# Feed-forward weights loaded and summed ahead of the rows of attention A, and row maxima sent out by two heads

**Profile.** The page is one execution under the profiler, slowest core; times in us unless marked ns, Lnnn a source line. Parts: engine busy times, 40 slices in busy tenths (PEclk is TensorE's granted clock), DMA queues, the critical chain, the costliest instruction groups (busy, mean ns, idle before and its releaser), DMA issues.

```text
span 312.2 us, 4706 instructions; the slowest of 8 cores (309.9 to 312.2 us)
## 1 busy us (share of the span) xinstructions
PE 259.7 (83%) x1609; PEld 217.4 (70%) x1609; DVE 212.5 (68%) x496; ACT 154.8 (50%) x311; POOL 140.0 (45%) x132
## 2 busy tenths in 40 slices
PE   7499760896988779889899899699996989899895
PEld 5378440653745658667789789598895989897774
DVE  7767970369633577984697876949789497766543
ACT  9501602354466315323696837448482684946242
POOL 9610100097000021975577739567594756452300
PEclk9679655699799999979999979899995999999998
DMA  6919996000000620341000400305012000000000
GB/s 172 282 56 124 117 122 133 2 5 3 0 4 0 186 85 0 79 152 41 0 2 1 143 10 0 120 1 149 4 45 74 2 0 3 0 0 2 0 2 35
DMA packets 7759, 16.83 MB, mean 54 GB/s; under 512 B 1272, under 2 KB 3832, under 8 KB 7736
## 3 DMA queue, kind: packets, MB, share of 16 engines
q1 hardware_dynamic: 6640, 14.90, 19.2%
q10 hardware_dynamic: 1096, 1.64, 4.6%
HBM read 13.06 MB, written 0.26 MB: 43 GB/s over the span
## 4 chain that ended last, share of the span: by engine, by line
PE 38%; DVE 26%; issue 11%; POOL 11%; DMA 7%; ACT 5%; SPq 1%; DVEq 0%; POOLq 0%; ACTq 0%
PE psum L1433 8%; DMA ffn_raw<-in_w 6%; PE psum L1096 6%; PE psum L1284 4%; PE psum L1459 3%; DVE attn L923 3%; PE psum L1185 3%; DVE kst L930 2%; PE psum L1202 2%; POOL ninv L443 2%; PE psum L1120 2%; DVE big_lo L881 2%; POOL kvinv L439 2%; PE psum L1165 2%; DVE qinv L945 1%
## 5 line engine op out<-in xcount | busy, mean ns | idle before, releaser
L794 DVE CUSTOM_DVE_ANT_0 xn<-psum,maskrow 128x512 f32<-128x512 f32 (+1 forms) x64 | 27.4, 487 | 20.5 <-PE psum L1165 20.1
L624 ACT ACTIVATE relu<-psum,bias,scale 128x256 f32<-128x256 f32 x64 | 31.8, 569 | 6.5 <-PE psum L1420 4.9
L400 POOL TENSOR_TENSOR w_lo<-w_raw,w_hi 128x512 fp32r<-128x512 f32 (+1 forms) x24 | 29.3, 1233 | 11.8 <-DVE w_hi L863 11.8
L1433 PE MATMUL psum<-attn,vsb 128*128 128x256 f32 x128 | 33.8, 413 | 0.0
L554 ACT ACTIVATE U<-psum 128x512 f32<-128x512 f32 (+1 forms) x48 | 22.2, 530 | 18.2 <-PE psum L1190 18.2
L923 DVE TENSOR_TENSOR attn<-relu 128x512 f32<-128x512 f32 x32 | 27.7, 869 | 4.1 <-ACT relu L624 4.0
L1185 PE MATMUL psum<-qs,ks 128*128 128x512 f32 (+1 forms) x64 | 19.2, 398 | 12.8 <-DMA qs<-mT 12.5
L1433 PEld LDWEIGHTS psum<-attn,vsb 128*128 128x128 f32 x128 | 25.9, 213 | 3.5
L435 POOL TENSOR_TENSOR kvinv<-kvss,expo 128x8 f32<-128x8 f32 x8 | 13.1, 1636 | 29.4 <-DVE kvss L970 29.4
L1165 PE MATMUL psum<-ks,qs 128*128 128x512 f32 (+1 forms) x64 | 21.0, 455 | 3.1 <-DVE mx L794 2.2
L1185 PEld LDWEIGHTS psum<-qs,ks 128*128 128x128 f32 x64 | 12.8, 221 | 14.9 <-DMA qs<-mT 13.6
(11 more groups left out here) (205 smaller groups left out, 779.6 us busy)
## 6 DMA issues: line engine op xcount, KB each, us to landing
w_raw<-in_wb SPq DMA_DIRECT2D x8, 896.0 KB, 5.8
ffn_raw<-in_w SPq DMA_DIRECT2D x3, 768.0 KB, 8.6
qs<-U SPq DMA_DIRECT2D x12, 128.0 KB, 10.8
ks<-U ACTq DMA_DIRECT2D x12, 128.0 KB, 12.4
qw_raw<-in_wq SPq DMA_DIRECT2D x4, 256.0 KB, 6.1
U<-in_wqk SPq DMA_DIRECT2D x2, 384.0 KB, 6.9
xres<-in_x SPq DMA_DIRECT2D x2, 256.0 KB, 3.0
U<-in_consts SPq DMA_DIRECT2D x2, 128.0 KB, 6.5
```

Of the source, the lines that this page charges most:

```text
L400: pool.tensor_tensor(w_lo[p % 2][:, at], w_raw[p % 2][:, at], w_hi[p % 2][:, at].bitcast(F32), ALU.subtract).then_inc(w_lo_set, 1)
L624: act.activation(relu[hh][:, j, :], bank[SIM_BANKS[j // 2]][:, (j % 2) * OWN:(j % 2 + 1) * OWN], ACT.Relu, bias=bias[p % 2][:, j, hh:hh + ...
L794: last = dve.tensor_tensor_reduce(masked[:, (3 * n + j) % 2, c:c + w], bank[to][:, c:c + w], maskrow[:, S - w:S], 1.0, -3.0e38, ALU.add, A ...
L1433: last = pe.matmul(bank[AGG_BANKS[hh]][:, 0:OWN], vsb[p % 2][:, j, hh, :], attn[hh][:, j, :], start=(j == 0), stop=(j == TB - 1))
```

**Old kernel.**

| what | value |
|---|---|
| time before, median of 3 | 314.04 us (313.8 to 314.5) |
| profiled execution, its own time | 313.96 us |
| its span, slowest core | 312.2 us (cores: 309.9 to 312.2) |
| busy in the span: TensorE, VectorE | 259.7 us (83%), 212.5 us (68%) |
| busy in the span: ScalarE, GpSimd | 154.8 us (50%), 140.0 us (45%) |
| 34.00 to 45.00 us: TensorE, VectorE busy; granted clock | 9.46 us, 10.46 us; 0.50 |
| 45.00 to 54.00 us: TensorE, VectorE busy; granted clock | 0.00 us, 0.27 us; 0.50 |
| 54.00 to 64.00 us: TensorE, VectorE busy; granted clock | 7.84 us, 4.45 us; 0.66 |

**Reference program.**

```python
q = concat([q_sem, rope(q_geo)]);  k = concat([k_sem, rope(k_geo)])   # 16 heads, 8 + 8 wide
scores = einsum('bhqd,bhkd->bhqk', q, k) / sqrt(16)
scores = where(causal, scores, finfo.min)
out = einsum('bhqk,bhkd->bhqd', softmax(scores), v) @ Wo.T
...
def quantize(w):                      # w1, w2: 704 x 256, w3: 256 x 704
    gamma = mean(abs(w))
    return clip(round(w / (gamma + 1e-8)), -1, 1)
```

**Modification.** The third feed-forward weight is issued with the other two, ahead of the rows. ScalarE splits the output weight and sums the first two weights before the rows and the third between the second and the third group; the total is formed on TensorE ahead of `scores1`. SyncE issues four of the six rows of each group, ScalarE two. Maxima go out after every two heads instead of four, in eight transfers, and `scores2` runs four heads behind instead of six; the negation is a subtraction from zero of two tensors instead of a product with a constant. The work around these (values, transposes, normalisation) is placed anew. TensorE gets ten products of ones between and behind the first transposes, and GpSimd pads the values later.

```diff
+PIECE = 2
+PIECES = H // PIECE
...
-        mx = sb("mx", [P, GH * TB])
-        m2 = sb("m2", [P, MROWS * GH * TB], F32R)
-        mT = sb("mT", [MROWS * GH * TB, P])
+        mx = sb("mx", [P, PIECE * TB])
+        m2 = sb("m2", [P, MROWS * PIECE * TB], F32R)
+        mT = sb("mT", [MROWS * PIECE * TB, P])
...
-        m_in = [sem(f"m_in{k}") for k in range(NG)]
+        m_in = [sem(f"m_in{q}") for q in range(PIECES)]
...
         STEPS = NG * GH
-        LAG = 6
+        LAG = 4
         STACKED = 6 * 16
...
-        def stack_rows(eng, g, s):
-
-            slots = ((0, 2), (1,)) if s == 0 else ((0, 1), (2,))
-            for a in range(2):
-                eng.wait_ge((pj_hi, pj_lo)[a], g + 1)
-                for slot in slots[a]:
-                    eng.dma_start((qs, ks)[s][slot * DH:(slot + 1) * DH, g, :, :].rearrange("p h t -> p (h t)").bitcast(F32),
-                                  parts[64 * s:64 * (s + 1), g, a]).then_inc(stack_in[g], 16)
+        def stack_row(eng, g, s, slot, a):
+
+            eng.dma_start((qs, ks)[s][slot * DH:(slot + 1) * DH, g, :, :].rearrange("p h t -> p (h t)").bitcast(F32),
+                          parts[64 * s:64 * (s + 1), g, a]).then_inc(stack_in[g], 16)
...
                          wo_a.rearrange("(k p) c -> p k c", p=P)).then_inc(woa_in, 16)
-            sp.wait_ge(ks_ones, 2)
+            sp.wait_ge(ks_warm, 1)
+            sp.wait_ge(ks_ones, 1)
             sp.wait_ge(qs_zero, 2)
...
             sp.dma_start(w12_raw[:, 1], w12[1].rearrange("(k p) f -> p k f", p=P)).then_inc(ffn_in[1], 16)
+            sp.dma_start(w3_raw, w3.rearrange("(f p) c -> p f c", p=P)).then_inc(ffn_in[2], 16)
             for g in range(NG):
-                stack_rows(sp, g, 0)
-            sp.dma_start(w3_raw, w3.rearrange("(f p) c -> p f c", p=P)).then_inc(ffn_in[2], 16)
+                sp.wait_ge(pj_hi, g + 1)
+                stack_row(sp, g, 0, 0, 0)
+                stack_row(sp, g, 0, 2, 0)
+                sp.wait_ge(pj_lo, g + 1)
+                stack_row(sp, g, 0, 1, 1)
+                stack_row(sp, g, 1, 2, 1)
             sp.dma_start(ls_sb[:, :, :], ls).then_inc(ls_in, 16)
...
                 pool.memset(of_groups(big_lo, k, SWAPPED, 0).bitcast(F32), 0.0).then_inc(wq_zero, 1)
-            pool.memset(vg[:, :, :, :], 0.0).then_inc(vg_pad, 1)
-            pool.wait_ge(vg_pad, 1)
-
-            pool.memset(vg[:, :, :, DH:DH + 1], 1.0).then_inc(vg_pad, 1)
             pool.memset(ks[:, 2:NG, :, :].bitcast(F32), 1.0).then_inc(ks_ones, 1)
...
                                    ALU.subtract).then_inc(wq_lo[0], 1)
+            pool.memset(vg[:, :, :, :], 0.0).then_inc(vg_pad, 1)
+            pool.wait_ge(vg_pad, 1)
+
+            pool.memset(vg[:, :, :, DH:DH + 1], 1.0).then_inc(vg_pad, 1)
             pool.wait_ge(wa_hi, 1)
...
+            act.wait_ge(woa_in, 16)
+            act.activation(woa_hi[:, :, :].rearrange("p k c -> p (k c)"), woa_raw, ACT.Copy).then_inc(wa_hi, 1)
+            for w in range(2):
+                sum_weights(w)
+
             for g in range(NG):
...
                 act.activation(parts[:, g, 0].bitcast(F32R), rot[:, g % 2, 1], ACT.Copy).then_inc(pj_hi, 1)
-                stack_rows(act, g, 1)
+                act.wait_ge(pj_hi, g + 1)
+                stack_row(act, g, 1, 1, 0)
+                stack_row(act, g, 1, 0, 0)
+                if g == 1:
+                    sum_weights(2)
             act.wait_ge(vg_pad, 2)
...
                                ACT.Copy).then_inc(v_out, 1)
-            act.wait_ge(woa_in, 16)
-            act.activation(woa_hi[:, :, :].rearrange("p k c -> p (k c)"), woa_raw, ACT.Copy).then_inc(wa_hi, 1)
-            for w in range(3):
-                sum_weights(w)
-
-            def max_out(k):
-                act.wait_ge(m_tr, k + 1)
-                if k >= 1:
-                    act.wait_ge(m_in[k - 1], 16)
-                act.activation(mT[:, :], bank[TR_BANK][0:MROWS * GH * TB, 0:P], ACT.Copy).then_inc(m_copied, 1)
-                act.wait_ge(m_copied, k + 1)
-                act.wait_ge(p1_red, 12 * (k + 1))
-                act.dma_start(qs[KROWS:KROWS + MROWS, k, :, :].rearrange("p h t -> p (h t)").bitcast(F32), mT[:, :]).then_inc(m_in[k], 16)
+            act.wait_ge(as_tot, 1)
+            act.activation(total[:, :], bank[TR_BANK][:, 0:3], ACT.Copy).then_inc(tot_out, 1)
+
+            def max_out(q):
+                k, g = divmod(PIECE * q, GH)
+                act.wait_ge(m_tr, q + 1)
+                if q >= 1:
+                    act.wait_ge(m_in[q - 1], 16)
+                act.activation(mT[:, :], bank[TR_BANK][0:MROWS * PIECE * TB, 0:P], ACT.Copy).then_inc(m_copied, 1)
+                act.wait_ge(m_copied, q + 1)
+                act.wait_ge(p1_red, 3 * PIECE * (q + 1))
+                act.dma_start(qs[KROWS:KROWS + MROWS, k, g:g + PIECE, :].rearrange("p h t -> p (h t)").bitcast(F32),
+                              mT[:, :]).then_inc(m_in[q], 16)
...
                 exps(u)
-                if u % 4 == 2 and u // 4 + 1 < NG:
-                    max_out(u // 4 + 1)
-                if u == 1:
-                    act.wait_ge(as_tot, 1)
-                    act.activation(total[:, :], bank[TR_BANK][:, 2 * P:2 * P + 3], ACT.Copy).then_inc(tot_out, 1)
-                if u % 4 == 2 and u >= 6:
-                    ot_out((u - 6) // 4)
+                if u % 2 == 0 and u // 2 + 1 < PIECES:
+                    max_out(u // 2 + 1)
+                if u % 4 == 1 and u >= 5:
+                    ot_out((u - 5) // 4)
                 if u == 14:
...
             dve.memset(zero[:, :], 0.0).then_inc(warm_set, 1)
-            dve.memset(ks[:, 0:2, :, :].bitcast(F32), 1.0).then_inc(ks_ones, 1)
+            dve.memset(ks[:, 0:2, :, :].bitcast(F32), 1.0).then_inc(ks_warm, 1)
             for h in range(2):
...
-                g = n % GH
                 for j, (to, its) in enumerate(P1_BANKS):
                     dve.wait_ge(p1_mm, 3 * n + j + 1)
-                    if g == 0 and j == 0 and n:
-                        dve.wait_ge(m_split, 2 * (n // GH))
+                    if n % PIECE == 0 and j == 0 and n:
+                        dve.wait_ge(m_split, 2 * (n // PIECE))
                     if 3 * n + j >= 2:
...
                         last = dve.tensor_tensor_reduce(masked[:, (3 * n + j) % 2, c:c + w], bank[to][:, c:c + w], maskrow[:, S - w:S], 1.0, -3.0e38,
-                                                        ALU.add, ALU.max, mx[:, TB * g + it:TB * g + it + 1])
+                                                        ALU.add, ALU.max, mx[:, TB * (n % PIECE) + it:TB * (n % PIECE) + it + 1])
                         c += w
...
-            def split_max(k):
-
-                n = GH * TB
-                dve.wait_ge(p1_red, 12 * (k + 1))
-                if k >= 1:
-                    dve.wait_ge(m_tr, k)
-                dve.tensor_scalar(m2[:, 0:n], mx[:, :], -1.0, None, ALU.mult).then_inc(m_split, 1)
-                dve.wait_ge(m_split, 2 * k + 1)
+            def split_max(q):
+
+                n = PIECE * TB
+                dve.wait_ge(p1_red, 3 * PIECE * (q + 1))
+                if q >= 1:
+                    dve.wait_ge(m_tr, q)
+                dve.tensor_tensor(m2[:, 0:n], zero[:, :].broadcast_to([P, n]), mx[:, :], ALU.subtract).then_inc(m_split, 1)
+                dve.wait_ge(m_split, 2 * q + 1)
                 dve.scalar_tensor_tensor(m2[:, n:2 * n], mx[:, :], -1.0, m2[:, 0:n].bitcast(F32), ALU.mult, ALU.subtract).then_inc(m_split, 1)
...
                 row_max(n)
-                if n % GH == GH - 1:
-                    split_max(n // GH)
-                if n == 14:
+                if n % PIECE == PIECE - 1:
+                    split_max(n // PIECE)
+                if n == 11:
                     normalise(0)
+            normalise(1)
             ternary(0)
-            normalise(1)
             attended_low(0)
...
         def _(pe):
+            def ln_transpose_half(u, h):
+                tiles, _, done = ln_half(u, h)
+                pe.wait_ge(ln_xn, done)
+                for k in range(KD):
+                    for i, t in enumerate(tiles):
+                        c = (k * len(tiles) + i) * P
+                        last = pe.transpose(bank[LN_BANKS[u][h]][:, c:c + P], xn[:, t, k * P:(k + 1) * P], ident)
+                last.then_inc(ln_tp, 1)
+
             def ln_transpose(u):
                 for h in range(2):
-                    tiles, _, done = ln_half(u, h)
-                    pe.wait_ge(ln_xn, done)
-                    for k in range(KD):
-                        for i, t in enumerate(tiles):
-                            c = (k * len(tiles) + i) * P
-                            last = pe.transpose(bank[LN_BANKS[u][h]][:, c:c + P], xn[:, t, k * P:(k + 1) * P], ident)
-                    last.then_inc(ln_tp, 1)
+                    ln_transpose_half(u, h)
...
+            def warm_ones(n):
+                for _ in range(n):
```

(62 more changed lines are left out.)

**Forecast.** One chain through attention A, from 30.80 us to the last exponentials at 98.61, was taken to bound the kernel. 314.0 less 12.5 at the start, with the 16 heads even, gave 301.5 us, range 297 to 308.

**Outcome.** Faster: a run takes 3.8% less time than it did.

The changed kernel takes 302.1 us (median of 4 runs, 301.66 to 302.57) where the kernel before took 313.92 us beside it; the ratio is 0.9622, 95% interval 0.9601 to 0.9642. The forecast was 301.5 us. The profiled execution took 302.13 us, with a span of 300.1 us on the slowest core against 312.2 before.

The account below looks back on a forecast made before the run.

Parts of the forecast that it names:

- the main cause: Third feed-forward weight, issued behind attention A's rows: its landing costs the chain 18.59 us; issued ahead, the stall goes.
- the gain at the start: First transposed scores of attention A, at 56.16 us before: forecast to start about 12.5 us earlier.
- the gain in the 16 heads: Attention A from 56.16 to about 100 us: savings and added costs taken as even, so no gain.
- the landing of the first maxima: First maxima of two heads, queued on ScalarE's DMA queue behind the last key rows: arrival put at 43 to 44 us.
- The way to a slower end named in the prediction: First maxima wait for empty queues near 48, eight transfers stall TensorE 2.26 us each, slower clock: about 316; slower 0.04.
- the 4.02 us negation: Negation of one group's maxima, among the 16 heads: with another form its 4.02 us should go.
- three more heads that share TensorE with row scores: Among the 16 heads: 12 instead of 9 transposed heads share TensorE, 0.91 us each, 2.7 us together lost.
- eight transfers instead of four: Small transfers of maxima among the 16 heads, about 2.26 us each: may still show as a cost.
- the warming products: TensorE products ahead of the projection: counted as neutral.

**Why the prediction was right.**

The forecast, 301.5 us, is 0.6 us from the measured 302.1, and the main cause was the one forecast. That it came out so close is luck: the gain at the start was put at twice its size, the gain in the 16 heads at nothing, and the two made up for each other (12.5 us forecast; 6.25, 4.94 and 0.9 measured).

**The third weight's place in the DMA order was the main cause, as forecast.** Before, this weight landed at 52.07 us behind the rows of attention A, ScalarE needed its sum before it sent out the first maxima, and TensorE stood idle for 11.84 us. With that load moved ahead of the rows and nothing else changed, the kernel took 309.38 us against 314.81, ratio 0.9819: 5.4 of about 12 us, and the largest part that one edit gave.

**The start gained half of what was forecast.** The first transposed scores were to gain 12.5 us; they gained 6.25 (56.16 to 49.91). The step that failed is the landing of the first maxima, put at 43 to 44 us because they would follow the last key rows in ScalarE's queue. They were issued at 40.47 and landed at 49.87. It isn't their queue: with every row on SyncE's queue and the maxima alone on ScalarE's, they took 12.35 us, landed at 50.68, and the kernel took 302.05 us. It isn't the issue either: with the old form of the negation, which put the issue off by 3.72 us, they landed at 49.93. In all these kernels they land between 49.9 and 50.7 us on the slowest core, 1 to 2 us after the rows have drained, and the rows fill the DMA engines from about 24 us on at some 120 GB/s. The way to a slower end named in the prediction had this half right (queues empty near 48).

**The 16 heads were to come out even and gained 4.94 us.** That is the time from the first transposed scores to the last exponentials; further down the heads are counted from the first to the last exponentials. The prediction set the end of the 4.02 us negation against three more heads that share TensorE with row scores (12 instead of 9, 2.7 us) and against eight transfers instead of four. The count is off: TensorE scored seven heads ahead of the first transposed scores before and scores five now, so 11 heads instead of 9 follow, 1.8 us at the same 0.91 each. The transfers cost little: the changed kernel's list of waits has, for TensorE's transposed products,

```profile
PE psum L1208 <- DMA qs<-mT: 6.7, 3, 5.8
```

6.7 us in three waits, of which 5.8 is the first start, so under 1 us for the seven others. Without the long negation more than its 4.02 us could be gained, because behind such a hold (the time for which the negation waited while GpSimd compared a weight) the idle TensorE also lost its clock. With the load order alone, two cores of one execution show that share: behind a hold of 3.39 us one ran at 0.50 from 72 to 76 us and took 42.41 us for the heads, behind a hold of 3.64 us the other stayed at 1.00 and took 39.90. The changed kernel stays at 1.00 from 60 us to the end of the heads.

**The long negation went away for another reason than the one given.** The prediction gave its new form the credit. With the old form put back, the changed kernel took 302.38 us, ratio 0.9599, which is no difference. With the new form added to the early load alone, it or the operation behind it was still held 2.31 to 3.23 us on every core; the shorter hold was worth some 2.5 us there (306.83 us against 309.38), but it stayed among the heads. What took it out of them is the time of GpSimd's comparisons of the weights, which such an operation has to wait for: with the sums early they run from 36 to 49 us, ahead of the first transposed scores. Load, sums and comparisons early, with maxima still by four heads and the old form, took 37.34 us for the 16 heads against 41.49 before and 36.54 with the whole change. That kernel's ratio was 0.971 (0.9614 to 0.9806). With the comparisons alone put back under the heads of the changed kernel, the two cores on which a negation met them took 39.90 and 40.17 us for the heads and the six others 35.10 to 35.38.

**What stays open.** The maxima by two heads, the shorter lag, the split of the rows over the queues and the warming products together hold the rest: 0.8 us among the heads of the slowest core, and, by the ratios 0.971 and 0.9622, some 3 us of the time, with an interval too wide to size it. In the profiled executions most of that lies behind the last exponentials (2.3 of 3.3 us between the slowest cores' spans), where the kernel without these parts ran at a granted clock of 0.77 and 0.81 for 8 us; why it fell there is open. Of these parts only the split of the rows was varied by itself: with all of them in SyncE's queue the time stayed the same (302.05 us). The warming products counted as neutral, and no run shows what they do. On the slowest core the first row scores start 1.53 us later (32.33 against 30.80); the first rows were issued 0.95 us later (22.64 against 21.69), behind a ScalarE that waited 2.19 us for the second weight before it could split them.

**What to carry to other kernels.**

Before moving a load off the critical path, ask what else is in the DMA engines in that stretch: the first transfer behind it is held by the traffic and not by its own queue, so the gain ends where the traffic drains. When an engine that is off the path moves in time, look at what it ran beside: here GpSimd's earlier comparisons gave nearly all that the 16 heads gained, and a change of form that was made against the same hold gave some 2.5 us while the comparisons ran under the heads and nothing once they had moved. A hold of 3 us on a small operation can cost more than 3 us when TensorE's clock falls behind it, here 4.6 to 4.8 us.

**What the runs showed of the hardware.**

GpSimd's comparison of a 128x1536 weight takes 4.15 us, and small VectorE operations on SBUF alone (0.17 us) that start inside it were held in two ways. The product of one tensor with a constant waited for the comparison's end: in the kernel before 71.17 + 4.01 = 75.18 against 71.00 + 4.16 = 75.16, and with the load order alone 65.85 + 3.39 = 69.24 against 65.06 + 4.16 = 69.22. Operations on two tensors were let go about 3.3 us after the comparison had begun: in the changed kernel 36.81 + 2.68 = 39.49 against 36.19 + 3.3, and with the comparisons late 64.32 + 2.88 = 67.20 against 63.90 + 3.3. One that started 0.04 us behind the comparison (64.92 against 64.88) was not held. The row maxima, which read PSUM and SBUF, weren't held: their mean is 487 ns before and after.

The Trainium skill, in "SBUF — State Buffer", section "SBUF: two separate sides", calls the pair of ports that VectorE and GpSimd share an exclusive lock, kept for a whole instruction, against VectorE operations in a two-port mode or with two SBUF inputs. The trace agrees that operations with two inputs in SBUF are held, but not on how long: they went on some 0.85 us before the comparison's end. The product with a constant was held to the comparison's end; it has one input in SBUF, and that it ran in a two-port mode is not shown by any run here.

Eight kilobytes of maxima took 9.40 us to land while the rows filled the DMA engines, and 1.90 us at 58.18, when these were idle.

Behind such a hold the granted clock differed from core to core of one execution, and the time of the 16 heads (first to last exponentials) with it. With the two-tensor negation and the early load, five cores stayed at 1.00 and took 38.91 to 38.94 us; three fell to 0.86 to 0.88 between 68 and 72 us and 0.70 to 0.71 between 72 and 76, and took 39.87 to 40.11.
